# Statistics of the first 1,024 tokens and their v in two groups of 512, and spills, x tiles, B and chunks moved to other places in the program

**Profile.** The page is one execution under the profiler, slowest core; times in us unless marked ns, Lnnn a source line. Parts: engine busy times, 40 slices in busy tenths (PEclk is TensorE's granted clock), DMA queues, the critical chain, the costliest instruction groups (busy, mean ns, idle before and its releaser), DMA issues.

```text
span 2688.1 us, 30043 instructions; the slowest of 8 cores (2659.3 to 2688.1 us)
## 1 busy us (share of the span) xinstructions
PE 2561.8 (95%) x11692; PEld 1143.2 (43%) x11692; DVE 962.9 (36%) x1497; ACT 392.6 (15%) x538; POOL 202.8 (8%) x373
## 2 busy tenths in 40 slices
PE   5799869996999999999999999999999999999998
PEld 1244324433444444444444444444444444444443
DVE  3545336833444456511114564411000111144444
ACT  2432123202222100000001110000000000000000
POOL 0000000001000001000000000000000000000000
PEclk9899989998999999999999999999999999999999
DMA  8388964899555345544447877754444444467664
GB/s 204 70 145 175 188 160 90 179 188 158 78 87 91 60 77 93 105 79 78 73 85 149 208 192 154 152 96 75 79 79 73 77 79 77 73 135 154 147 144 109
DMA packets 101130, 316.87 MB, mean 118 GB/s; under 512 B 12032, under 2 KB 28672, under 8 KB 100864
## 3 DMA queue, kind: packets, MB, share of 16 engines
q0 software_dynamic: 65424, 195.06, 44.1%
q1 hardware_dynamic: 31392, 107.27, 14.5%
q10 hardware_dynamic: 4176, 12.63, 1.7%
HBM read 476.36 MB, written 33.57 MB: 190 GB/s over the span
## 4 chain that ended last, share of the span: by engine, by line
PE 82%; DMA 14%; DVE 1%; ACT 1%; issue 1%; SPq 0%; DVEq 0%; POOL 0%; ACTq 0%; POOLq 0%
PE ps L432 23%; PE ps L390 21%; PE ps L409 21%; PE ps L328 8%; DMA hspill<-arena 7%; PE ps L271 4%; DMA arena<-xT 4%; PE ps L440 2%; PE ps L307 1%; DMA maskspill<-tm_mask 1%; DMA cmask_sb<-cmask 1%; DMA arena<-wst 1%; PE ps L252 1%; PE ps L281 1%; DVE arena L515 0%
## 5 line engine op out<-in xcount | busy, mean ns | idle before, releaser
L390 PE MATMUL ps<-arena 128*128 128x512 bf16 x2816 | 625.5, 380 | 8.4 <-DMA arena<-wst 4.8
L409 PE MATMUL ps<-arena 128*128 128x512 bf16 x2816 | 623.9, 380 | 0.0
L432 PE MATMUL ps<-arena 128*128 128x512 bf16 x2816 | 618.2, 379 | 0.0
L772 DVE TENSOR_TENSOR arena<-arena,ps 128x512 bf16<-128x512 f32 x176 | 120.5, 687 | 874.6 <-PE ps L409 871.0
L390 PEld LDWEIGHTS ps<-arena 128*128 128x128 bf16 x2816 | 276.1, 98 | 343.6 <-issue 13.6
L409 PEld LDWEIGHTS ps<-arena 128*128 128x128 bf16 x2816 | 276.1, 98 | 332.8 <-issue 3.0
L432 PEld LDWEIGHTS ps<-arena 128*128 128x128 bf16 x2816 | 275.5, 98 | 332.3
L1156 POOL DMA_DIRECT2D arena<-wst x336 | 178.5, 532 | 2325.2 <-PE ps L390 593.2
L980 ACT ACTIVATE arena<-ps 128x512 f32<-128x512 f32 x176 | 104.9, 597 | 1109.2 <-PE ps L390 1109.1
L328 PE MATMUL ps<-arena 128*128 128x512 bf16 x1024 | 234.2, 387 | 24.1 <-ACT arena L878 24.1
L351 PE MATMUL ps<-arena 128*128 128x512 bf16 x1024 | 230.4, 384 | 0.0
(11 more groups left out here) (156 smaller groups left out, 1098.9 us busy)
## 6 DMA issues: line engine op xcount, KB each, us to landing
arena<-wst POOLq DMA_DIRECT2D x336, 512.0 KB, 5.9
arena<-xT SPq DMA_DIRECT2D x104, 512.0 KB, 7.0
hspill<-arena SPq DMA_DIRECT2D x32, 512.0 KB, 10.4
arena<-hspill SPq DMA_DIRECT2D x32, 512.0 KB, 5.0
out<-arena SPq DMA_DIRECT2D x32, 512.0 KB, 3.6
arena<-xNB POOLq DMA_DIRECT2D x16, 512.0 KB, 11.9
arena<-xT POOLq DMA_DIRECT2D x16, 512.0 KB, 10.6
rr_bc<-hspill ACTq DMA_DIRECT2D x16, 512.0 KB, 5.8
```

Source lines behind the costliest of these rows:

```text
L390: mm = E.matmul(ps[bank][:, :], wg[:, k * 128:(k + 1) * 128], h2_pl[k][:, q * 512:(q + 1) * 512], start=k == 0, stop=k == NK - 1)
L409: mm = E.matmul(ps[bank][:, :], wu[:, k * 128:(k + 1) * 128], h2_pl[k][:, q * 512:(q + 1) * 512], start=k == 0, stop=k == NK - 1)
L432: mm = E.matmul(ps[b0 + q][:, :], wd[:, i * 128:(i + 1) * 128], ff_pl[j][:, q * 512:(q + 1) * 512], start=j == 0, stop=j == FFC - 1)
L772: E.tensor_tensor(ff_pl[j][:, q * 512:(q + 1) * 512], t5[q], ps[2 * gu_pair(s, 2 * j + q) + 1][:, :], AL.mult).then_inc(ff_rdy, 1)
```

**Starting point.**

- time, median of 3 runs: 2700.52 us (2687.52 to 2958.54)
- profiled execution's own time: 2689.94 us
- its span, slowest core: 2688.1 us (eight cores: 2659.3 to 2688.1)
- PE busy: 2561.8 us, 95%
- DVE, ACT, POOL busy: 962.9, 392.6, 202.8 us
- HBM read, written: 476.36 MB, 33.57 MB
- gate (L390), up (L409), down (L432) matmuls: 625.5, 623.9, 618.2 us
- wv (L328), wo (L351) matmuls: 234.2, 230.4 us
- chunk matmuls with B (L271): 114.5 us

**Reference program.**

```python
xn = layernorm(x)                      # x [4, 4096, 2048]; no scale, eps 1e-5
# recurrent branch, 256 complex states
Bu = xn @ (gamma * B).T                # real and imaginary part
h[t] = A * h[t-1] + Bu[t]
s = real(h @ C.T) + D * xn
# feed-forward branch with a router
routed = sigmoid(xn @ w_router + b_router) > 0.5
h1 = rmsnorm(xn, norm1_w)
v = h1 @ wv + bv                       # 2048 x 2048
h = xn + v @ wo                        # 2048 x 2048
h2 = rmsnorm(h, norm2_w)
mlp = (silu(h2 @ w_gate) * (h2 @ w_up)) @ w_down   # 5632 wide
g = silu(where(routed, h + mlp, xn))
out = x + s * g
```

**Modification.** The five small operands move from ScalarE's queue to the head of SyncE's, and the first weight tile waits for the fourth x transfer. x of the first half comes in 16 transfers of two channel tiles by 512 tokens, the first 512 tokens first. One matmul with a two-column operand (ones and router weights) gives sum and router row together; mean, squares, factors and their way through HBM are done per group of 512 tokens, on ScalarE's queue. The second group's squares are taken of x less its mean. v of the first five channel tiles is computed for the first group, then for the second; eight tiles of v lie in another tensor (`Hbf`). Of the first half, the spills of the last eight tiles of h are issued after its last wo group. Six x tiles of the second half are loaded earlier, two of them into `xl`. B is loaded six weight tiles later, chunks 0 and 1 after the first and the third gate or up tile, in that order; chunk waits are per quarter, and the `STARTS` move by zero or one. The table of powers and the decay parts are computed at other times, with scratch elsewhere.

```diff
-STARTS = [2, 5, 8, 11, 14, 16, 18, 20]
+STARTS = [3, 6, 9, 12, 14, 16, 19, 21]
...
+def xh_no(s, d):
+    if s == 0:
+        return d if d < 8 else None
+    return None if d in (4, 5) else 8 + d if d < 4 else 6 + d
 def hsq_no(s, d):
-    return 32 + NK * s + d
+    return 16 + NK * s + d
+V0_ORDER = ([(e, 0) for e in range(NR)] + [(e, 1) for e in range(NR)]
+            + [(e, q) for e in range(NR, NK) for q in range(2)])
+def v_unit(s, i):
+    return V0_ORDER[i] if s == 0 else (i // 2, i % 2)
+def st_tile(i):
+    at = [6 + (25 * t) // 15 for t in range(NK)]
+    return at.index(i) if i in at else None
...
-    v_pl = [arB(2 * e, TS) for e in range(NK)]
+    v_pl = [Hbf[:, e * TS:(e + 1) * TS] if e < 8 else arB(2 * e, TS) for e in range(NK)]
...
+    rowS0, rowQ0 = arF(112, TS), arF(116, TS)
+    x0_all = arF(0, NK * TS).rearrange("p (k t) -> p k t", k=NK)
+    sq0 = [arB(120 + k, 512) for k in range(NK)]
...
+        def sr_sum(k, q):
+            if k % 2 == 0:
+                E.wait_ge(x0_in[8 * q + k // 2], 16)
+            mm = E.matmul(ps[7][0:2, :], sw_sb[:, 2 * k:2 * k + 2], x0[k][:, q * 512:(q + 1) * 512],
+                          start=k == 0, stop=k == NK - 1)
+            if k == NK - 1:
+                mm.then_inc(sr_mm, 1)
+        def s_bcast(q):
+            E.wait_ge(row_cp, 2 * q + 1)
+            if q == 1:
+                E.wait_ge(m_rdy, 1)
+            E.matmul(ps[6][:, :], ones_f[0:1, :], rowS0[0:1, q * 512:(q + 1) * 512],
+                     start=True, stop=True).then_inc(sm_mm, 1)
+        def sq0_sum(k, q):
+            if q == 0 or k % 2 == 0:
+                E.wait_ge(sq0_a, k + 1 if q == 0 else NK + k // 2 + 1)
+            else:
+                E.wait_ge(sq0_d, k // 2 + 1)
+            mm = E.matmul(ps[4 + q][:, :], ones_bf[:, :], sq0[k], start=k == 0, stop=k == NK - 1)
+            if k == NK - 1:
+                mm.then_inc(sq0_mm, 1)
...
+                    if i == 0 and k % 4 == 0:
+                        E.wait_ge(xc_in[xc_buf[c]][k // 4], 16 * xc_use[c])
...
-            E.wait_ge(x0_in[k], 16)
-            for q in range(2):
-                mm = E.matmul(ps[2 + q][0:1, :], sw_sb[:, k:k + 1], x0[k][:, q * 512:(q + 1) * 512],
-                              start=k == 0, stop=k == NK - 1)
-            if k == NK - 1:
-                mm.then_inc(r_mm, 1)
-            square_sum(k, 4, k == 0, k == NK - 1)
+            sr_sum(k, 0)
+            if k >= 1:
+                sq0_sum(k - 1, 0)
         E.wait_ge(s2_ev, 1)
-        x_sum(0)
+        s_bcast(0)
+        sq0_sum(NK - 1, 0)
         for s in range(NSUB):
-            for e in range(NK):
+            for i in range(2 * NK):
+                e, q = v_unit(s, i)
+                u = 64 * s + i
                 wt = weights(w_p3(s, e))
-                for q in range(2):
-                    u = 64 * s + 2 * e + q
-                    if u == 2:
-                        E.wait_ge(row_cp, 1)
-                    if u >= 4:
-                        E.wait_ge(p_ev, u - 3 if s == 0 else u - 5)
+                if u >= 4:
+                    E.wait_ge(p_ev, u - 3 if s == 0 else u - 5)
+                for k in range(NK):
+                    if e == 0 and (q == 0 or s == 0):
+                        E.wait_ge(h1_rdy, NK * (q if s == 0 else 2) + k + 1)
+                    mm = E.matmul(ps[unit_bank(u)][:, :], wt[:, k * 128:(k + 1) * 128],
+                                  h1_pl[k][:, q * 512:(q + 1) * 512], start=k == 0, stop=k == NK - 1)
+                    if u == 0:
+                        if k == 0:
+                            E.wait_ge(row_cp, 1)
+                        if k < NK - 1:
+                            sr_sum(k, 1)
+                mm.then_inc(p_mm, 1)
+                if u == 0:
+                    sr_sum(NK - 1, 1)
+                if u == 1:
+                    s_bcast(1)
+                if u == 5:
+                    E.wait_ge(row_cp, 2)
                     for k in range(NK):
-                        if e == 0 and q == 0:
-                            E.wait_ge(h1_rdy, NK * s + k + 1)
-                        mm = E.matmul(ps[unit_bank(u)][:, :], wt[:, k * 128:(k + 1) * 128],
-                                      h1_pl[k][:, q * 512:(q + 1) * 512], start=k == 0, stop=k == NK - 1)
-                    mm.then_inc(p_mm, 1)
-                if s == 0 and e >= 1:
-                    if e == 1:
-                        E.wait_ge(row_cp, 2)
-                    square_sum(NK + e - 1, 4, e == 1, False)
-                if s == 1 and e < 2:
-                    square_sum(hsq_no(0, NK - 2 + e), 6, False, e == 1)
+                        sq0_sum(k, 1)
...
-                if s == 0 and j == 1:
+                if s == 0 and j == 2:
...
+        mean_0(0)
         for k in range(NK):
-            E.wait_ge(x0_in[k], 16)
-            if k == 0:
-                continue
-            E.tensor_tensor(accS, x0[0] if k == 1 else accS, x0[k], AL.add)
-            E.drain()
-            if k % 2 == 1 and k < 9:
-                decay_part(k // 2)
-        E.sem_inc(acc_rdy, 1)
-        mean_of(0)
+            x0_sub(k, 0)
+            if k == 7:
+                token_var(0)
+        token_mask(0)
+        mean_0(1)
         for k in range(NK):
-            h1_sub(0, k)
-            if k == 8:
-                token_var(0)
-            if k == 12:
-                token_mask(0)
-        E.wait_ge(bc_in, 48)
+            x0_sub(k, 1)
+            if k % 4 == 3:
+                v_out(0, k // 4)
+        E.drain()
+        E.wait_ge(sq0_mm, 1)
+        for k in range(1, NK, 2):
+            E.tensor_tensor(sq0[k], x0[k][:, 512:TS], x0[k][:, 512:TS], AL.mult).then_inc(sq0_d, 1)
+            if k == 7:
+                v_out(0, 4)
+        token_var(1)
+        token_mask(1)
...
+        def to_tokens(c):
+            cs = slice(c * 512, (c + 1) * 512)
+            E.wait_ge(row_cp, 2 * c + 2)
+            M, Q, R = tm_cols(c)[0:3]
+            E.dma_start(out=M, in_=rowS0[0:1, cs]).then_inc(tm_in, 16)
+            E.dma_start(out=R, in_=rowS0[1:2, cs]).then_inc(tm_in, 16)
+            E.dma_start(out=Q, in_=rowQ0[0:1, cs]).then_inc(tm_in, 16)
+        def to_rows(c):
+            cs = slice(c * 512, (c + 1) * 512)
+            E.wait_ge(tm_root, c + 1)
+            for i in range(2):
+                E.dma_start(out=rowsp[i:i + 1, cs].rearrange("o (p j) -> (o p) j", j=4),
+                            in_=tm_cols(c)[7 + i]).then_inc(row_out, 16)
+            E.wait_ge(tm_msk, c + 1)
+            E.dma_start(out=masksp[0:1, cs].rearrange("o (p j) -> (o p) j", j=4),
+                        in_=tm_mask[:, 4 * c:4 * c + 4]).then_inc(row_out, 16)
+        def to_all(c):
+            cs = slice(c * 512, (c + 1) * 512)
+            E.wait_ge(row_out, 48 * (c + 1))
+            E.dma_start(out=rr1_bc[:, cs], in_=rowsp[1:2, cs].broadcast_to([128, 512])).then_inc(bc_in, 16)
+            E.dma_start(out=r_bc[:, cs], in_=rowsp[0:1, cs].broadcast_to([128, 512])).then_inc(bc_in, 16)
+            E.dma_start(out=mask_bc[:, cs], in_=masksp[0:1, cs].broadcast_to([128, 512])).then_inc(bc_in, 16)
...
+            E.activation(sq0[k], x0[k][:, 0:512], AF.Square, bias=0.0, scale=1.0).then_inc(sq0_a, 1)
+        E.wait_ge(sr_mm, 1)
+        E.copy(rowS0[0:2, 0:512], ps[7][0:2, :]).then_inc(row_cp, 1)
+        E.wait_ge(sq0_mm, 1)
+        E.copy(rowQ0[0:1, 0:512], ps[4][0:1, :]).then_inc(row_cp, 1)
+        to_tokens(0)
         E.wait_ge(small_in, 80)
         for k in range(NK):
-            if k % 2 == 0 and k < 8:
-                decay_part(k // 2)
-            E.wait_ge(x0_in[k], 16)
-            square(k, x0[k])
-        E.wait_ge(r_mm, 1)
-        rows_out(rowR, 2)
-        E.wait_ge(hsq_mm, NK)
-        rows_out(rowQ, 4)
+            h1_scale_0(k, 0)
+            if k == 9:
+                token_root(0)
+            if k == 11:
+                to_rows(0)
...
+        E.dma_start(out=sw_sb[:, :], in_=router_w.ap()).then_inc(small_in, 16)
+        E.dma_start(out=vp[:, :], in_=vparams.ap()).then_inc(small_in, 16)
+        E.dma_start(out=small[:, 0:4], in_=lru_in.ap()).then_inc(small_in, 16)
+        E.dma_start(out=br_sb[:, :], in_=brouter.ap()).then_inc(small_in, 16)
+        E.dma_start(out=cmask_sb[:, :], in_=cmask.ap()).then_inc(small_in, 16)
+        x_all = xT.ap().rearrange("(k p) t -> p k t", p=128)
+        for q in range(2):
+            cs = slice(q * 512, (q + 1) * 512)
+            for i in range(NK // 2):
+                E.dma_start(out=x0_all[:, 2 * i:2 * i + 2, cs],
+                            in_=x_all[:, 2 * i:2 * i + 2, cs]).then_inc(x0_in[8 * q + i], 16)
+        for n in range(NK + 2):
             xl_load(n)
-        for n in range(3):
-            xh_load(n)
-        to_tokens(0)
-        to_rows(0)
-        for n in range(2, NK + 2):
-            xl_load(n)
+            if n == 5:
+                E.wait_ge(sq0_mm, 2)
+                for d in range(3):
+                    xh_load(0, d)
...
```

(198 more changed lines are left out.)

184 lines of the change are left out of this document (82 added, 102 removed).

**Outcome.** New time over old: 0.9889, so faster.

| | before | after |
|---|---|---|
| time, median of 19 runs | 2695.31 us | 2664.59 us |
| ratio, 95% interval | | 0.9889 (0.9865 to 0.9914) |

The kernel became 1.1% faster, not the 2.6% forecast; 2664.59 us lies just above the range of 2588 to 2662 us, and the gain, about 30 us by the ratio, is less than half of the 71 us forecast.

A forecast was written before the change was run, and what follows sets the result against it. TensorE, busy 95% of the span, was taken as the limit, its work unchanged; only gaps could be won. Terms of 21, 22, 20 and 8 us sum to 71 us, from 2690 to about 2620 us, range 2588 to 2662.

The forecast's parts named there:

- halves are half the transfer and half the statistics: At the start: factors of the first 512 tokens near 70 us, the second near 108 us, 21 us won.
- the 21 us forecast: Start of the kernel: nine v groups done by 108 us move the virtual start from 97.7 to 77 us.
- 22 us were forecast from spills leaving a crowded stretch: Between 320 and 530 us: eight of sixteen spills leave, winning 22 us of about 37 idle plus slow clock.
- 20 and 8 us were forecast from x tiles, B and chunks: 20 us between 530 and 730 us from earlier x tiles, later B and chunks; 8 us from chunk waits per quarter.
- The 34 us of idle time and slow clock: Between 530 and 730 us: 28.1 us idle at clock 0.94, counted as about 34 us, of which 20 come back.
- the strongest way to the other side: Deferred spills, B, chunks stall gate weights 20 us; queued small transfers eat the start's gain: about 2680 us; within 2%, chance 0.29.

**Why the prediction was right about the later stages and wrong about the start.**

**The outcome.** The change made the kernel 1.1% faster (ratio 0.9889, interval 0.9865 to 0.9914) where 2.6% were forecast. The gain comes from the later stages: spills issued after the stage that they crowded, x tiles of the second half fetched earlier, B and chunks later. Put alone on the kernel before, these parts gave a ratio of 0.9853 (0.9812 to 0.9895), so the new start added nothing to it that the runs show. How much each part gave was not tried. By itself the start lost 8 us: the first wo matmul came at 226.2 us in the mean of four cores, against 218.5 us; the stage behind it gave 3 to 10 us of that back.

**What failed: "halves are half the transfer and half the statistics".** From this the prediction took that the first 512 tokens' factors would land near 70 us and the second's near 108 us, and that 21 us would be won. They landed at 78.6 and 126.8 us (core 1). The first half of x did come early: v began at 40 us instead of 78.5. But the way of the factors, from the layout by token through HBM and back as a broadcast, did not halve. From the mask's write to the end of its broadcast it took 16.9 us before for 1,024 tokens, and after it 23.5 and 24.0 us for 512 each, the second behind the first, since the second group's squares stand behind v's evacuation, which waits for the first group's factors. Had each trip taken half of 16.9 us, the first group's factors would have landed near 64 us and the second's, even with its trip begun as late as measured, near 111 us (an estimate from these rows). As it was, TensorE did eight groups of v by 102 us and stood for 28 us.

**That this trip is the cause was shown in two ways.** With the first group's factors also broadcast to the second, so that no second trip was waited for (that kernel leaves out the second group's own factors), the stop shrank from 28.0 to 3.4 us, the first wo matmul came 17 us earlier, and the kernel took 0.9814 of the time before (0.9765 to 0.9863). With both trips kept, but each group's factors laid out as 8 tokens on 64 partitions instead of 4 on 128, the second trip took 14.2 us instead of 24.0 (core 1), the first wo matmul came 15 us earlier, and the ratio was 0.9827 (0.9772 to 0.9882). So halving the tokens made the trip longer, not shorter, because it halved the pieces: rows from 32 to 16 bytes and mask from 8 to 4 bytes per partition. The change had also moved these transfers from SyncE's queue to ScalarE's; that is not the cause, since the faster layout kept ScalarE's. Nor is traffic beside them needed: from 60 to 80 us, during the first trip, the DMA engines of core 1 were 8 to 9% busy. The Trainium skill, "DMA: Bandwidth & Descriptors", section "Specifications", says that transfers under 512 B become a read-modify-write; that small pieces cost more, these runs bear out, that this is the mechanism, no run here shows. Its section "Anatomy of one DMA — SWDGE (gpsimd) path" gives a fixed cost of about 2.0 us per DMA for transfers that GpSimd issues. Here ScalarE issued them: the move of a row into the token layout took 2.02 us in the second group and 8.95 us in the first, where x was still loading, and the mask's write of 512 bytes in 4-byte pieces 8.55 us in the second; the measurement decides.

**What the second trip does not explain.** Without the wait for it the first wo matmul came at 209.0 us, 9.5 us earlier than before and not the 21 us forecast. Of the 29 us that the start missed, 17 are the second trip's; the other 12 were not tried apart. In that run the first group's factors still came through the small pieces, TensorE waiting 5.3 us for them on core 1, and the second group's were still written, an x tile beside them taking 19.6 us.

**The wait that the profile names was not the cause.** The 28 us stand at a sum of squares that waits for ScalarE. With the first two sums put behind the eleventh group, one more group ran, TensorE then stood 25.2 us at the evacuation of v, and the first wo matmul came at 225.5 us instead of 226.2. ScalarE and VectorE work in their fixed order, so the factors' lateness shows at whatever TensorE reaches first.

**What was right, with sizes.** For the stretch from the first wo matmul to the second half's wo, 22 us were forecast from spills leaving a crowded stretch; it measured 17.5 us (11.2 and 6.3). That is not the spills' alone: with the later stages' part of the change put alone on the kernel before, the stretch gained 7.0 us (263.8 to 256.7), so the term was too large for what it named, and part of the 17.5 us is the start's giving back or the spread between executions. For the stage of the second half's wo and the gate stage, 20 and 8 us were forecast from x tiles, B and chunks; they measured 11.3 and 16.2 us. Only the sums, 28 and 27.5, compare well, because the forecast read the 20 us in a window (530 to 730 us) that reaches over 120 us into the gate stage. The 34 us of idle time and slow clock from which it took them are a slip: 28.1 us idle and 6% of 171.9 us busy make 38. The second half's wo stage now runs without a gap, 116.5 us between its first matmul and the first gate matmul, and from 940 to 1100 us, where the chunks had been waited for, core 1's TensorE is busy all 160 us instead of 155.5. Of the strongest way to the other side, which would have ended near 2680 us, one half did not come, a collision of spills, B and chunks at the entry to the gate stage: core 1 waited 3.4 us in all for a weight tile. The other half, small transfers eating the start's gain, did come, but mostly by the size of their own pieces and not, as it said, by queueing behind large ones.

**The sum.** Forecast 21 + 22 + 28 = 71 us; measured -8 + 17.5 + 27.5 = 37 us on these cores, and about 30 us on the slowest cores by the ratio. Of the 34 us missing on these cores, 29 are the start.

**What to carry to other kernels.**

Split a stage in halves only after separating what scales with the size from what is a fixed trip: a round trip of statistics through HBM was paid twice in series, and each trip grew because its pieces were cut smaller. When such a table is halved, halve the partitions and keep the bytes per partition: here that took the second trip from 24.0 to 14.2 us. And read a long wait as the end of a line: move the named instruction, and if another one waits as long in its place, look for what all of them wait for.

**What was not expected of the hardware.**

While the small pieces were under way, large transfers stood too. Windows of core 1 between the mask's write and the end of its broadcast (busy us of TensorE, its weight loads, VectorE, ScalarE and GpSimd, then granted clock, share of busy DMA engines, GB/s), in the changed kernel:

```profile
102.00:112.00 10.00, 0.23 (x2) 0.00 (x0) 0.24 (x2) 0.00 (x0) 0.53 (x1) 0.70 1.22 54
112.00:121.00 9.00, 0.00 (x0) 0.00 (x0) 0.00 (x0) 0.00 (x0) 0.00 (x0) 0.50 0.64 29
121.00:127.00 6.00, 0.00 (x0) 0.00 (x0) 0.01 (x1) 0.00 (x0) 0.00 (x0) 0.50 0.44 113
```

and with 8 tokens on 64 partitions:

```profile
95.00:103.00 8.00, 0.00 (x0) 0.00 (x0) 0.00 (x0) 0.00 (x0) 0.53 (x1) 0.75 0.66 103
103.00:110.00 7.00, 0.00 (x0) 0.00 (x0) 0.07 (x1) 0.00 (x0) 0.00 (x0) 0.50 0.40 84
```

In both, a tile of weights was issued together with the mask's write. With the smaller pieces the engines count as busy and move 54 and then 29 GB/s, and that tile took 21.2 us to land (18.7 to 21.2 us on cores 0 to 3); with the larger ones 103 and 84 GB/s, and it took 6.4 us (6.4 to 11.0 us). So a write of 4.6 KB in pieces of 16 and 4 bytes (two rows and the mask) held up the weights beside it; by what, these runs do not say. The granted clock also fell to 0.50, which is the lower of its two levels (1.2 GHz), while TensorE stood; the next two groups of v then took 8.20 us instead of 7.07.
